# Casting the expert weights in quarter pieces, one in each scan step

## What was changed

Before, a cast was a whole transfer in every fourth step: four of `scr_out` (128 rows of 4096) and 32 of `scr_e` (two pieces of 128 rows of 4096). Now one transfer of 128 rows of 2048 is issued in each step from 14 on, 8 for `scr_out` and 128 for `scr_e`, with the same pause around the ends of the quarters. The last is at step 173, where it was 181. The counts that the readers wait for follow.

```diff
-CASTS = [step for step in range(17, 200, 4) if 4 <= step % 64 < 56][:36]
+CASTS = [step for step in range(14, 200) if 4 <= step % 64 < 56][:136]
...
-                    sy.wait_ge(d_wo, 64)
+                    sy.wait_ge(d_wo, 128)
...
-                sy.wait_ge(d_ce[x.expert], 32)
+                sy.wait_ge(d_ce[x.expert], 128)
...
-            n_cast, n_first = 0, 2
+            n_first = 2
...
-                if step in CASTS[:4]:
-                    hf, u = CASTS.index(step) // 2, CASTS.index(step) % 2
+                if step in CASTS:
+                    n = CASTS.index(step)
+                    half = slice(2048 * (n % 2), 2048 * (n % 2 + 1))
                     g.wait_ge(v_hc, step)
-                    g.dma_start(scr_out[hf, u], w_out[hf, u]).then_inc(d_wo, 16)
-
-                if step in CASTS[4:]:
-                    e, wi = (15 + n_cast // 2) % 16, n_cast % 2
-                    src = (s_w1, s_w2)[wi] if e == 15 else (e_w1, e_w2)[wi][e]
-                    g.wait_ge(v_hc, step)
-                    g.dma_start(scr_e[e, wi], src).then_inc(d_ce[e], 16)
-                    n_cast += 1
+                    if n < 8:
+                        g.dma_start(scr_out[n // 4, n // 2 % 2][:, half], w_out[n // 4, n // 2 % 2][:, half]).then_inc(d_wo, 16)
+                    else:
+                        e, wi, piece = (15 + (n - 8) // 8) % 16, n // 4 % 2, n // 2 % 2
+                        src = (s_w1, s_w2)[wi] if e == 15 else (e_w1, e_w2)[wi][e]
+                        g.dma_start(scr_e[e, wi, piece][:, half], src[piece][:, half]).then_inc(d_ce[e], 16)
```

More of the change, by code:

```diff
@@ L977, in load_e @@
                         g.wait_ge(p_c, 4 * k + 2 + 2 * piece)
-                g.wait_ge(d_ce[x.expert], 32)
+                g.wait_ge(d_ce[x.expert], 128)
                 g.dma_start(wbuf(x.buf, m, piece), scr_e[x.expert, m, piece]).then_inc(e_done(i, m, piece), 16)
```

## The program it belongs to

```python
xz = x @ in_proj_w;  x_, z = split(xz)
x_ = silu(causal_conv4(x_) + conv_b)                  # depthwise
dt, Bm, C = ...                                       # from x_ @ x_proj_w
h_t = exp(dt_t * A) * h_(t-1) + dt_t * x_t * Bm_t     # 2048 steps, 2048 x 16 states
y = (h_t . C_t + x_ * D) * silu(z)
x = x + layernorm(y @ out_proj_w)
h = layernorm(x)
ffn = relu(h @ sW1 + sb1) @ sW2 + sb2                 # shared expert
ffn += sum_e cw[e] * (relu(h @ eW1[e] + eb1[e]) @ eW2[e] + eb2[e])   # top 3 of 15
out = x + layernorm(ffn)
```

## Baseline

| | |
|---|---|
| median of 3 runs (lowest, highest) | 2436.54 us (2398.43, 2486.89) |
| the profiled execution: its own time | 2407.67 us |
| its span on the slowest core (core 1) | 2406.1 us; cores 2370.9 to 2406.1 |
| busy: PE, PEld, DVE, ACT, POOL | 74%, 43%, 68%, 64%, 12% |
| the chain over the span | PE 33%, DMA 26%, DVE 17%, issue 15%, ACT 8% |
| GpSimd's DMA queue, whole span | 171.14 MB, 34.8% of 16 engines |
| 200 to 1420 us: scans L1220, 339 of them | 769.2 us busy, 2279 ns each; 180.6 us idle before them, 164.8 until PE's `ps_b` |
| 200 to 1420 us: products L1236, 170 of them | 205.0 us busy, 1206 ns each |
| `scr_e` casts issued (32) | from 307.2 to 1399.8 us |

### Profiler output for the unedited kernel

The page is one execution under the profiler, slowest core; times in us unless marked ns, Lnnn a source line. Parts: engine busy times, 40 slices in busy tenths (PEclk is TensorE's granted clock), DMA queues, the critical chain, the costliest instruction groups (busy, mean ns, idle before and its releaser), DMA issues.

```text
span 2406.1 us, 40497 instructions; the slowest of 8 cores (2370.9 to 2406.1 us)
## 1 busy us (share of the span) xinstructions
PE 1768.7 (74%) x12872; PEld 1033.3 (43%) x12872; DVE 1637.9 (68%) x1620; ACT 1532.0 (64%) x2746; POOL 291.1 (12%) x339
## 2 busy tenths in 40 slices
PE   3776676675646578866776887769999876689995
PEld 1333333333323335433443454446676444156661
DVE  1499988997769789977976699969899520300003
ACT  5768775665577568658856586777888442244543
POOL 0000000020001100200021112002322121022220
PEclk9888888878877889978888898989999988699998
DMA  9534376525955553348569784224766757799966
GB/s 198 165 90 76 63 109 101 86 72 103 202 163 95 114 129 78 104 127 171 134 81 177 176 201 131 103 89 141 210 229 213 239 153 226 268 306 307 303 237 218
DMA packets 80861, 384.22 MB, mean 160 GB/s; under 512 B 21102, under 2 KB 29934, under 8 KB 52872
## 3 DMA queue, kind: packets, MB, share of 16 engines
q0 software_dynamic: 24576, 171.14, 34.8%
q1 hardware_dynamic: 56072, 210.40, 27.6%
HBM read 412.03 MB, written 123.64 MB: 223 GB/s over the span
## 4 chain that ended last, share of the span: by engine, by line
PE 33%; DMA 26%; DVE 17%; issue 15%; ACT 8%; POOL 1%; DVEq 1%; ACTq 0%; SPq 0%; POOLq 0%
DVE ahv L1220 9%; DMA dg<-scr_dg 8%; DMA scr_y<-ysc,sinfo 5%; PE ps_r L1683 5%; PE ps_y L1812 5%; PE ps_b L1796 4%; PE ps_r L1840 3%; DVE ahv L1236 3%; PE ps_r L1721 3%; DMA scr_x<-xt 3%; PE ps_r L1855 3%; PE ps_b L1840 2%; PE ps_b L1855 2%; PE ps_r L1697 2%; ACT ahv L1538 2%
## 5 line engine op out<-in xcount | busy, mean ns | idle before, releaser
L1220 DVE TENSOR_TENSOR_SCAN ahv<-ahv,ps_b 128x1024 f16<-128x1024 f16 x512 | 1158.4, 2277 | 220.1 <-PE ps_b L1796 202.6
L1538 ACT ACTIVATE ahv<-ds,kc 128x511 f16<-128x511 f16 x1024 | 678.3, 713 | 271.8 <-DVE ahv L1220 271.1
L1796 PE MATMUL ps_b<-bcrep,wbt 128*128 128x128 f16 x4096 | 350.0, 229 | 213.6 <-DVE ahv L1220 208.6
L1796 PEld LDWEIGHTS ps_b<-bcrep,wbt 128*128 128x128 f16 x4096 | 275.7, 102 | 291.1 <-issue 266.5
L1812 PE MATMUL ps_y<-ahv,km 128*128 128x512 f16 x1024 | 307.0, 428 | 68.3 <-DVE ahv L1236 66.3
L1236 DVE TENSOR_TENSOR ahv<-ahv,bcrep 128x2048 f16<-128x2048 f16 x256 | 312.2, 1220 | 0.0
L1683 PE MATMUL ps_r<-xlnT,wr 128*128 128x512 bf16 x896 | 244.5, 422 | 44.3 <-DMA wr<-scr_in 39.1
L1097 DVE BATCH_NORM_STATS2 bst<-ps_r 128x6 f32<-128x512 f32 x6 | 4.2, 698 | 350.8 <-PE ps_r L1869 350.7
L1812 PEld LDWEIGHTS ps_y<-ahv,km 128*128 128x128 f16 x1024 | 91.5, 103 | 181.5 <-issue 130.1
L1683 PEld LDWEIGHTS ps_r<-xlnT,wr 128*128 128x128 bf16 x896 | 94.7, 108 | 172.9 <-issue 95.2
L1855 PE MATMUL ps_r<-wa,hT 128*128 128x512 bf16 x568 | 138.0, 387 | 4.3 <-ACT hT L1497 3.2
(11 more groups left out here) (237 smaller groups left out, 2322.0 us busy)
## 6 DMA issues: line engine op xcount, KB each, us to landing
scr_e<-e_w POOLq DMA_DIRECT2D x30, 2048.0 KB, 20.3
wa<-scr_e POOLq DMA_DIRECT2D x56, 1024.0 KB, 8.3
wr<-scr_in SPq DMA_DIRECT2D x24, 1024.0 KB, 12.5
wa<-scr_e SPq DMA_DIRECT2D x24, 1024.0 KB, 13.0
bcrep<-scr_e SPq DMA_DIRECT2D x20, 1024.0 KB, 18.8
xt<-x SPq DMA_DIRECT2D x30, 512.0 KB, 5.3
wr<-scr_out SPq DMA_DIRECT2D x14, 1024.0 KB, 7.4
bcrep<-scr_bc SPq DMA_DIRECT2D x16, 512.0 KB, 4.4
```

The lines of the kernel that those rows point to most:

```text
L1220: v.tensor_tensor_scan(hv[:, k % 3, 2 * e:2 * e + 2].rearrange("p n t -> p (n t)"), av[:, k % 2, 2 * e:2 * e + 2].rearrange("p n t -> p (n ...
L1538: inst = s.activation(av[:, k % 2, m, 1:T], dtv[:, s_ % 2, 1:T], ACT.Exp, scale=k_a[:, s_ % 16, 4 * j + m:4 * j + m + 1])
L1796: inst = t.matmul(XB[e][:, m, b * 128:(b + 1) * 128], wbt[:, s_ % 2, b * 128:(b + 1) * 128], dia[:, at, b * 128:(b + 1) * 128], start=True ...
```

## A guess before measuring

VectorE sets the scan's pace at 5.8 us a step, plus waits for TensorE. From the profiled 2407.67 us, 90 us less idle time gives about 2318, put at 2325 us because the median before lies higher; range 2255 to 2410.

## Timing with the edit

Run time went down by 1.6%.

The changed kernel takes 2359.28 us (median of 4 runs, 2357.30 to 2360.67), the kernel before 2417.48 us in the same comparison (2396.10 to 2486.89). The ratio is 0.9841, 95% interval 0.9817 to 0.9865; it leaves out executions in which one die ran at a lower clock, and so is nearer to 1 than the two medians are. Faster by 1.6%, then: some 38 us, where about 90 were forecast. The profiled executions took 2407.67 and 2360.67 us; the first is some 10 us longer than the two shortest times of the kernel before (2396.10 and 2398.43), so differences between profiled executions come out larger than 38 us.

What follows compares the result with a forecast made beforehand.

Steps and rivals of the forecast that it cites:

- Main cause: During the scan, `dg` loads of 21 and 22 us behind whole casts delay TensorE's convolutions, and VectorE idles waiting for `ps_b`.
- the base of the sum: VectorE's 180.6 us idle ahead of the scans, 200 to 1420 us: about half, 90 us, would go, all on the path.
- The stretch from 150 to 250 us: Part of the scan taken as having no casts in flight, with VectorE 99% busy there.
- a piece in 5.1 us, inside its step: Casts during the scan: time goes with size, so a quarter piece takes about 5.1 us, in a step of at least 5.8.
- The way to a slower time: Shorter rows cost casts a fifth or more, every `dg` load finds one in flight: idle +60 us, 2470 us; slower: 0.11.
- Loads fall from 21 us to 8 to 12, and the stores and other loads with them.: `dg` loads on the chain before convolutions fall from some 21 us to 8 to 12; stores and other loads fall too.
- GpSimd is idle enough.: GpSimd, which issues the casts, has room to issue 100 more transfers at 0.5 us each.

## Review

### Why the prediction had the cause right and the size wrong

The kernel before cast its expert weights in whole transfers of 2 MB written, every fourth scan step; the change issues quarter pieces, one in each step. The prediction said that loads of 21 us behind such casts starve TensorE and through it the scan on VectorE, that the quarter pieces would take away about half of the 180.6 us that VectorE idled ahead of the scans between 200 and 1420 us, and that this would give 2325 us, 90 us less on the path. Measured: 2359.28 us, a ratio of 0.9841 (0.9817 to 0.9865), some 38 us.

- **Main cause, in the direction forecast.** The long waits behind whole casts went. As means over the cores of one profiled execution each, the idle time ahead of the scans fell from 201.7 to 155.5 us and the span from 2388.8 to 2341.0: nearly all of it lies on the path. TensorE's waits for `dg`, the convolution's diagonal matrix, fell from a mean of 55.7 to 25.5 us. The change cuts the transfers to quarters, makes their packets an eighth as long and spreads them over the steps. The same pieces as whole rows, cut and spread but with packets as long as before, gave a ratio of 0.980 (0.969 to 0.991); the half-row pieces in the old bursts, cut and with short packets, gave 0.985 (0.977 to 0.993). So neither short packets nor spreading is needed for the gain. The cut is in both and was not tried by itself, and between them and the change the intervals tell no difference.
- **The step that failed: the base of the sum.** "About half of the 180.6 us" took all of VectorE's idle time in the stretch with casts as the casts' doing, and took it from the worst core. From 200 us on, over the same 345 scans or so, the mean over the cores was 162.9 us before and 116.6 after; with the casts of the 15 routed experts left out, 54.4 us stayed. What those casts cost is 108.5 us; half of that is 54, and 46 came, 43%. The stretch from 150 to 250 us, in which VectorE was 99% busy, had stood for the scan without casts. Two casts of the output projection's weights were issued in it, at 212.7 and 235.8 us; and with the routed experts' casts left out VectorE is still only 87% busy between 1150 and 1250 us on core 0.
- **A second step that failed: a piece in 5.1 us, inside its step.** A cast of 1 MB written took 10.3 us and one of 2 MB 20.3 on the worst core, and a line through them gave 5.1 for the half MB. With room for each (72 of the 136 pieces, one in every second step) the cores' medians were 6.5 to 8.5 us, already over the 5.8 us of a step; one in every step, 12.2 us on core 0, where two or more were then in flight 54% of the time. The half rows have a part in it: whole-row pieces landed in 9.4 us on core 0. By the Trainium skill, page "DMA: Bandwidth & Descriptors", section "Bandwidth", transfers should be batched to 1 MiB or more; its table is for loads into the on-chip memory. The casts from memory to memory here point the same way (packets of 32 KB took a mean of 3.39 us on core 0 in whole casts, 4.15 us in spread pieces of 0.5 MB), but the pieces also ran beside each other, so that the size alone does it is not shown.
- **The way to a slower time.** The prediction's rival was that a piece outlasts its step, every `dg` load finds one in flight, and the idle time grows by 60 us. Its condition came true: 136 of the 144 `dg` loads whose landing the trace gives found a piece in flight at issue. The price did not: a load issued beside one piece took a median of 6.6 us and beside two or more 11.9, no more than the 12.7 beside one whole cast.
- **What the overlap cost.** With only 72 of the 136 pieces, one in every second step, the idle time over the whole span was 104.9 us, 10 above the 95.1 without the routed experts' casts; with all 136 it was 155.5, 60 above. So what the casts still cost does not go with their bytes; most of it appears when pieces are one step apart. That the overlap of pieces is the reason is likely, not shown: whole-row pieces overlapped less (two or more in flight 38% of the time) and left 162.7 us.
- **"Loads fall from 21 us to 8 to 12, and the stores and other loads with them."** On core 0's chain the `dg` loads fell to 11 to 15 us. Over all 48 of them on that core the median is 11.5 us before and 11.3 after, the maximum 30.5 and 17.8: the typical load gained nothing, and TensorE had been paying for the long ones. The stores did not follow: those of the layer's tokens (`scr_x<-xt`) landed in a median of 18.7 us before and 21.3 after, over all cores.
- **"GpSimd is idle enough."** True of the engine, not of its queue: one gather of tokens, in the queue of the pieces, takes 38.85 us on core 0's chain, and TensorE waits 10.1 us for it, where before it did not wait for a gather during the scan. Over all cores the gathers' median during the scan is 21.5 us before and 27.0 after.

Why a smaller transfer's packets take longer for the same bytes, and how much of that is waiting, stays open. All of the casts at a lower pace, over more steps, were not tried.

### What to carry to other kernels

Before taking "half of the idle time" as a gain, find out how much idle time would stay without the suspected cause: a stretch elsewhere in the trace that looks free of it is a poor stand-in, and one run with the work left out measures it. When a large background transfer shares the DMA engines with small loads on the path, look at the longest load and the longest wait, not the median. Cutting the transfers helped here although a piece took 12.2 us and a new one came every 6; with twice the room most of the remaining cost was gone. So check how long a piece takes at the smaller size, by measuring it, before setting the pace.

### What was not expected of the hardware

- Casts from memory to memory of 2 MB written cost an estimated 6.5 us of 16 engines for a MB over the whole span, pieces of 0.5 MB a step apart 7.9 (whole rows) to 8.6 (half rows, eight times the packets), from the shares of GpSimd's queue with and without those casts. Between 700 and 800 us of core 0 it was 5.2, 9.1 and 9.3. Waiting beside other packets is included.
- Packets eight times shorter, at the same steps and with pieces of the same size, took the mean idle time ahead of the convolutions from 45.6 to 31.6 us, yet the kernel's time stayed within the noise: the pieces with short packets took longer to land (11.0 to 13.4 us, medians of the cores, against 7.7 to 9.4).
